# Layer 0 feed-forward: only the picked pairs of token and expert, in 127 tiles of 128 rows, gathered and fetched back by number

## The chip, the cores and the metric

One core of one Trainium2 chip runs the whole program. The metric is the device time of one execution in microseconds (us); the median of three runs of the kernel before is 7861.77 us (7859.23 to 7864.68).

The core has five engines with queues of their own, which meet only at semaphores and barriers: TensorE (PE in the profile; PEld is its loading of the stationary operand), VectorE (DVE), ScalarE (ACT), GpSimd (POOL) and SyncE (SP). DMA transfers are issued from an engine's queue and done by 16 DMA engines.

## What is computed

The program is a four-layer network on 1024 tokens of 256 features. The change is in the feed-forward of layer 0, a mixture of 64 experts of which each token uses its best 8:

```python
x = hidden_states.reshape(-1, D)                      # 1024 x 256
logits = x @ gate_w.T                                 # 64 experts
scores = softmax(logits)
topk_w, topk_ids = top_k(scores, 8)
topk_w = topk_w / (topk_w.sum(axis=-1, keepdims=True) + 1e-20)
# the 8192 pairs (token, expert), sorted by expert
g = ragged_dot(sorted_tokens, w_gate.swapaxes(1, 2), group_sizes)   # 256 -> 192
u = ragged_dot(sorted_tokens, w_up.swapaxes(1, 2), group_sizes)     # 256 -> 192
out = ragged_dot(silu(g) * u, w_down.swapaxes(1, 2), group_sizes)   # 192 -> 256
y = (unsorted.reshape(B * S, 8, D) * topk_w[..., None]).sum(axis=1)
```

Only 8 of 64 pairs of each token count; the other weights are zero. All is in float32.

## The kernel before

A stage of the program is a series of phases. A phase (the helper `phase`) opens a block in which each engine has its own list of work, and ends with a barrier of all engines.

`l0_ffn` normalises the tokens (`core.xn` by token, `core.xnT` by feature), multiplies by the gate, and picks the best 8 with VectorE: `weights[:, t, e]` is the share of expert e for the 128 tokens of group t, zero where the expert isn't picked, and `left` becomes a mask of the picks. Then it calls `sparse_experts`.

`sparse_experts` computes **every expert for every token** and lets the zero shares drop out. It takes the experts in pairs, since 2 x 192 hidden features are three full tiles of 128 rows (j = 0, 1, 2; the third holds 64 of each expert). A hardware loop (L1022) makes 16 passes, and a pass does two pairs (e = 0, 1). In a pass:

- TensorE first runs 12 units (e, j, n), n a half of the tokens: a unit is four products of 512 columns (L1054), gate and up, two steps over the features each. Then 48 products with the down weights (L1067), one for each e, j and group of 128 tokens, 256 columns wide.
- ScalarE takes silu of the gate bank (L1076), GpSimd multiplies by the shares where j is 2 (L1085), VectorE multiplies by the up bank (L1095), and at the down products adds into the residual `x_tok` (L1103, L1105), with the share as a scalar.
- SP loads the weights one pair ahead (L1032 to L1042). Every DMA of the program is issued by SP.

The shares are turned and written to `scratch_w` once, ahead of the loop (L999 to L1017).

Of the kernel before, what the change touches and what calls it, by code (L numbers as in the profile page):

```python
# [9 lines left out]
F32 = mybir.dt.float32  # L10
BF16 = mybir.dt.bfloat16
ALU = mybir.AluOpType
# [3 lines left out]
P = 128  # L16
# [917 lines left out]
def l0_ffn(core):  # L934
# [4 lines left out]
    with ExitStack() as c:  # L939
# [30 lines left out]
        sparse_experts(core, weights, E)  # L970


def sparse_experts(core, weights, E):

# [3 lines left out]
    HT3 = 3  # L978
    AHEAD = 2
    ORDER = (2, 0, 1)  # L980
    with ExitStack() as c:
        sb = core.allocator(c)
        wgu = [sb([P, CT, 2, HT3 * P]) for _ in range(AHEAD)]
        wd = [sb([P, HT3, C]) for _ in range(AHEAD)]
        shares = [sb([P, N]) for _ in range(AHEAD)]
        gs = sb([P, 3, BANK])
        h = sb([P, AHEAD, HT3, N])
        wT = sb([E, N])

        def share_loads(pair, slot):  # L990

            return [(shares[slot][64 * i:64 * i + 64, :],
                     d["scratch_w"][bass.ds(2 * pair + i, 1), :].to_broadcast([64, N])) for i in range(2)]

        with phase(core, "turned", "copied", "stored", "landed") as (block, turned, copied, stored, landed):
            @block.tensor
            def _(pe):
                for t in range(TT):
                    nc.tensor.transpose(ps[0:E, t // 4, (t % 4) * P:(t % 4 + 1) * P], weights[:, t, :],  # L999
                                        core.ident[:, :]).then_inc(turned, 1)  # L1000

            @block.scalar
            def _(act):
                for half in range(2):
                    act.wait_ge(turned, 4 * half + 4)
                    nc.scalar.copy(wT[:, half * BANK:(half + 1) * BANK], ps[0:E, half, :]).then_inc(copied, 1)

            @block.sync
            def _(sp):
                sp.dma_start(wgu[0][:, :, :, :], d["L0_ffn_wgu"][0]).then_inc(landed, 16)  # L1010
                sp.dma_start(wd[0][:, :, :], d["L0_ffn_wd"][0]).then_inc(landed, 16)
                sp.wait_ge(copied, 2)
                sp.dma_start(d["scratch_w"][0:E], wT[:, :]).then_inc(stored, 16)
                sp.dma_start(d["scratch_w"][E:E + 2], wT[0:2, :]).then_inc(stored, 16)
                sp.wait_ge(stored, 32)
                for dst, src in share_loads(0, 0):
                    sp.dma_start(dst, src).then_inc(landed, 16)  # L1017
                sp.wait_ge(landed, 64)

        UPS = 2 * HT3  # L1020
        DOWNS = 3 * TT
        with nc.Fori(0, E // (2 * AHEAD)) as q:  # L1022
            with phase(core, "wgu_b", "wd_b", "shares_b", "refilled", "up_ready", "silu_done", "shared", "h_ready",
                       "down_ready", "down_used") as (block, wgu_b, wd_b, shares_b, refilled, up_ready, silu_done,
                                                      shared, h_ready, down_ready, down_used):
                units = [(e, j, n) for e in range(AHEAD) for j in ORDER for n in range(2)]
                downs = [(e, j, t) for e in range(AHEAD) for j in ORDER for t in range(TT)]

                @block.sync
                def _(sp):  # L1030

                    sp.dma_start(wgu[1][:, :, :, :], d["L0_ffn_wgu"][AHEAD * q + 1]).then_inc(wgu_b, 16)  # L1032
                    for dst, src in share_loads(AHEAD * q + 1, 1):
                        sp.dma_start(dst, src).then_inc(shares_b, 16)
                    sp.dma_start(wd[1][:, :, :], d["L0_ffn_wd"][AHEAD * q + 1]).then_inc(wd_b, 16)
                    sp.wait_ge(up_ready, 2 * UPS)
                    sp.dma_start(wgu[0][:, :, :, :], d["L0_ffn_wgu"][AHEAD * q + 2]).then_inc(refilled, 16)
                    sp.wait_ge(shared, 2)
                    for dst, src in share_loads(AHEAD * q + 2, 0):
                        sp.dma_start(dst, src).then_inc(refilled, 16)  # L1040
                    sp.wait_ge(down_ready, DOWNS)
                    sp.dma_start(wd[0][:, :, :], d["L0_ffn_wd"][AHEAD * q + 2]).then_inc(refilled, 16)  # L1042
                    sp.wait_ge(refilled, 64)

                @block.tensor
                def _(pe):
                    for i, (e, j, n) in enumerate(units):
                        if i == UPS:
                            pe.wait_ge(wgu_b, 16)
                        if i >= 2:  # L1050
                            pe.wait_ge(h_ready, i - 1)
                        for kind in range(2):
# [6 lines left out]
                    for i, (e, j, t) in enumerate(downs):  # L1059
                        if i == 0:  # L1060
                            pe.wait_ge(h_ready, UPS)
                        if i == DOWNS:
                            pe.wait_ge(h_ready, 2 * UPS)
                            pe.wait_ge(wd_b, 16)
# [1862 lines left out]
```

## Time and profile before

| | |
|---|---|
| median of three runs | 7861.77 us |
| span of the profiled execution | 7862.4 us |
| first transfer of the experts' part to the first of the next stage | 1925.62 to 2963.49 us |
| TensorE busy in the loop, 1937.5 to 2963 us | 996.8 us of 1025.5, granted clock 1.00 |
| DMA engines busy in the loop | 18%, 53 GB/s |

The span is from the first to the last instruction of the profiled execution. Busy time is that of an engine's instructions; a group of instructions is given by its line, the engine, the operation, the tile that it writes and those that it reads, their shapes, and how many there are. The granted clock of TensorE is a share of its upper level, 2.4 GHz; 0.50 is its lower one, 1.2 GHz. A time under "idle before" is what the engine stood still ahead of an instruction, with the one that released it. An entry "SPq" is the issue of a DMA on SP's queue, not the transfer.

### The profile page before, as it was taken

The page shows a single profiled execution, that of the slowest core. Times are in us where ns is not written, and L with a number is a line of the kernel's source. Part 1 is how long each engine was busy: PE and PEld are TensorE (multiplying, and loading weights), DVE is VectorE, ACT ScalarE, POOL GpSimd, SP SyncE. Part 2 cuts the span into 40 slices and gives each one's busy share as a digit, 9 for nine tenths or more (in the row PEclk, how much of TensorE's full clock was granted, in tenths as well). Part 3 has the DMA queues.
Part 4 walks back from the last instruction along what each step waited for, and adds up shares of the span by engine and source line. Part 5 has one row for each costly group of instructions (what it writes and reads, how often), then busy time and mean ns, then how long its engine had stood idle before and what let it go on. Part 6 is the DMA issues. An engine that isn't in the chain of part 4 may idle for free. (4 is left out here: it accounts for less than half of the span.)

```text
span 7862.4 us, 107402 instructions
## 1 busy us (share of the span) xinstructions
PE 6708.1 (85%) x37050; PEld 3713.9 (47%) x37050; DVE 4566.5 (58%) x9087; ACT 3270.2 (42%) x7682; POOL 876.8 (11%) x813
## 2 busy tenths in 40 slices
PE   6889898886999996989889889687787898988887
PEld 3334343333555553545444555433332455556754
DVE  8768686656444442656567333497797544543641
ACT  2556565400111111545445311398898523542221
POOL 4222221022000002100000000210010000001110
PEclk8999998988999997999999899899998777998898
DMA  3323231100111113222221101322221100012100
GB/s 108 93 76 86 75 86 54 49 0 26 53 52 52 52 52 110 81 72 76 75 67 51 30 31 39 113 84 88 80 80 61 38 0 6 0 35 94 46 27 23
DMA packets 242846, 455.64 MB, mean 58 GB/s; under 512 B 23536, under 2 KB 164214, under 8 KB 223592
## 3 DMA queue, kind: packets, MB, share of 16 engines
q1 hardware_dynamic: 242408, 450.02, 19.2%
q8 instruction: 248, 4.06, 0.2%
q14 instruction: 190, 1.56, 0.1%
HBM read 362.63 MB, written 87.33 MB: 57 GB/s over the span
## 5 line engine op out<-in xcount | busy, mean ns | idle before, releaser
L2307 DVE TENSOR_REDUCE t<-banks 128x1 f32<-128x512 f32 x2048 | 1373.0, 690 | 368.1 <-PE banks L2190 303.7
L2395 ACT ACTIVATE t<-banks 128x1024 f32<-128x1024 f32 x1024 | 1043.4, 1024 | 783.4 <-PE banks L2219 778.6
L2190 PE MATMUL banks<-t 96*128 96x512 bf16 x2048 | 799.1, 395 | 204.0 <-PEq L64 87.2
L2633 ACT ACTIVATE t<-banks,t 128x256 f32<-128x256 f32 x2048 | 938.2, 523 | 77.0 <-DVE t L2570 57.3
L1054 PE MATMUL banks<-xn_feat,t 128*128 128x512 f32 x1536 | 665.3, 594 | 37.6 <-PEq L64 37.6
L2570 DVE TENSOR_REDUCE t<-banks 128x4 f32<-128x1024 f32 x512 | 623.8, 1219 | 99.5 <-PE banks L2516 58.9
L2236 PE MATMUL banks<-t 128*17 128x256 f32 x8192 | 642.6, 386 | 20.7 <-ACT t L2395 17.5
L2219 PE MATMUL banks<-t 97*128 97x256 bf16 x4096 | 649.9, 273 | 0.0
L2219 PEld LDWEIGHTS banks<-t 97*128 97x128 bf16 x4096 | 390.0, 98 | 256.3 <-issue 111.4
L2190 PEld LDWEIGHTS banks<-t 96*128 96x128 bf16 x2048 | 198.5, 97 | 655.8 <-DVE t L2307 337.5
L2633 ACT ACTIVATION_READ_ACCUMULATOR t<-banks,t 128x1 f32 x2048 | 503.4, 256 | 0.0
L1054 PEld LDWEIGHTS banks<-xn_feat,t 128*128 128x128 f32 x1536 | 291.3, 190 | 404.8 <-issue 404.8
L1095 DVE TENSOR_TENSOR t<-t,banks 128x512 f32<-128x512 f32 x192 | 132.1, 688 | 576.4 <-PE banks L1054 342.4
L2529 PE MATMUL banks<-t 128*17 128x256 f32 x4096 | 329.1, 407 | 155.6 <-DVE t L2581 103.9
L2516 PE MATMUL banks<-t 96*128 96x256 bf16 x2048 | 330.1, 287 | 104.6 <-issue 43.5
L2516 PEld LDWEIGHTS banks<-t 96*128 96x128 bf16 x2048 | 185.6, 103 | 321.3 <-ACT t L2633 155.2
L1067 PE MATMUL banks<-t 128*128 128x256 f32 x1536 | 334.1, 379 | 0.0
L1076 ACT ACTIVATE t<-banks 128x512 f32<-128x512 f32 x192 | 114.6, 597 | 516.1 <-PE banks L1054 516.1
L1998 PE MATMUL banks<-t 128*128 128x512 f32 x576 | 319.3, 639 | 9.5 <-issue 7.0
L2021 PE MATMUL banks<-t 128*128 128x256 f32 x1152 | 317.3, 398 | 1.1 <-DVE t L2066 1.1
L1450 ACT ACTIVATE t<-banks,t 128x256 f32<-128x256 f32 (+1 forms) x384 | 171.5, 452 | 342.3 <-DVE t L1416 342.3
L1067 PEld LDWEIGHTS banks<-t 128*128 128x128 f32 x1536 | 291.8, 190 | 46.5 <-issue 7.7
(389 smaller groups left out, 10209.7 us busy)
## 6 DMA issues: line engine op xcount, KB each, us to landing
scratch_k<-t SPq DMA_DIRECT2D x192, 384.0 KB, 14.5
t<-scratch_k SPq DMA_DIRECT2D x192, 384.0 KB
t<-in_ctxT SPq DMA_DIRECT2D x128, 512.0 KB, 15.4
t<-scratch_k SPq DMA_DIRECT2D x192, 256.0 KB
t<-in_L_ffn_wgu SPq DMA_DIRECT2D x33, 768.0 KB
t<-scratch_k SPq DMA_DIRECT2D x192, 128.0 KB
t<-in_L_ffn_w SPq DMA_DIRECT2D x18, 1024.0 KB
t<-scratch_w SPq DMA_DIRECT2D x66, 256.0 KB
```

The source lines that it names most:

```text
L1054: mm = nc.tensor.matmul(ps[:, 2 * (i % 2) + kind, :], wgu[e][:, k, kind, j * P:(j + 1) * P], core.xnT[:, k, n * BANK:(n + 1) * BANK], star ...
L1067: nc.tensor.matmul(ps[:, 4 + i % 4, 0:C], h[:, e, j, t * P:(t + 1) * P], wd[e][:, j, :], start=True, stop=True).then_inc(down_ready, 1)
L1998: mm = self.core.nc.tensor.matmul(self.out, self.w[:, k, f * P:(f + 1) * P], self.ctx[:, c % 2, k, :], start=k == 0, stop=k == CT - 1)
L2190: mm = nc.tensor.matmul(ps[:, 4 + g % 2, :], qstack[0:SHIFT, h, t * P:(t + 1) * P], kstack[0:SHIFT, h % 3, kc * KC:(kc + 1) * KC], start=T ...
L2219: mm = nc.tensor.matmul(out, kstack[:, h % 3, kt * P:(kt + 1) * P], qstack[:, h, :], start=True, stop=True, skip_group_check=bool(near))
L2236: mm = nc.tensor.matmul(ps[PART * j:PART * j + VW, OUT, 0:T], v[:, 4 * e + j, h, :], p[:, i % 3, j * T:(j + 1) * T], start=e == 0, stop=e ...
L2307: nc.vector.tensor_reduce(gm[:, h % 2, g // NK, g % NK:g % NK + 1], ps[:, 4 + g % 2, :], AX.X, ALU.max).then_inc(max_done, 1)
L2395: nc.scalar.activation(p[:, i % 3, :].rearrange("p (b t) -> p b t", b=2), ps[:, 2 * (i % 2):2 * (i % 2) + 2, :], ACT.Exp).then_inc(exp_don ...
L2516: mm = nc.tensor.matmul(ps[:, 2 * (i % 3) + j // 2, (j % 2) * T:(j % 2 + 1) * T], kstack[0:SHIFT, h % 3, kt * P:(kt + 1) * P], qstack[0:SH ...
L2529: mm = nc.tensor.matmul(ps[PART * j:PART * j + VW, OUT, 0:T], scaled[:, i % SL, j, :], p[:, i % SL, j * T:(j + 1) * T], start=e == 0, stop ...
L2570: nc.vector.tensor_reduce(nm[:, i % 4, :], ps[:, 2 * (i % 3):2 * (i % 3) + 2, :].rearrange("p b (j t) -> p (b j) t", j=2), AX.X, ALU.max, ...
L2633: nc.scalar.activation(p[:, i % SL, j * T:(j + 1) * T], ps[:, 2 * (i % 3) + j // 2, (j % 2) * T:(j % 2 + 1) * T], ACT.Exp, bias=nm[:, i % ...
```

## The change

`sparse_experts` and its loop go. `routed_experts` takes their place, with two phases and no hardware loop.

**First phase: numbering.** From the mask, two products on TensorE (L1030, L1031) and a chain on VectorE give each picked pair a slot: experts lie one behind the other, each rounded up to whole tiles of 128 slots, so 8192/128 + 63 = 127 tiles are enough for any picks. `table` holds the expert of each tile. SP writes the normalised tokens to `scratch_tok`, and zeros to `scratch_slots`. GpSimd then issues 64 indirect scatters (L1023), one for each of 8 groups of tokens and 8 picks: 128 token numbers of 4 bytes each go to their slots. SP reads the slots back, TensorE turns them (L1036), and `token[:, i]` is the list of 128 token numbers of tile i.

**Second phase: tiles and fetching back.** For each of 127 tiles GpSimd gathers 128 rows of 1 KB by number (fetch, L1098), TensorE turns them (`turn`, L1125), multiplies by gate and up in one product of 384 columns in two steps (`up`, L1135), turns the hidden rows (`turn_h`, L1144) and multiplies by the down weights (`down`, L1153). ScalarE copies the turned rows, takes silu, and copies the result `y`; VectorE multiplies by up and copies the turned hidden rows. GpSimd stores `y` to `scratch_made` (L1108). SP reads the tile's expert number into a register (L1087) and loads that expert's weights in one transfer (L1090, 128 rows of 5 KB). There are four buffers for rows, four for weights and three for y. Behind the last tile GpSimd issues 64 indirect gathers (L1114), which fetch back each pair's row by its slot, eight in flight, and VectorE adds them into `x_tok` with the pair's share.

GpSimd's queue before, one pass of the loop:

```order
L1022 UNCONDITIONAL_BRANCH
L1078 UNCONDITIONAL_BRANCH
L1085 TENSOR_TENSOR t<-t 128x512 x4
L61 UNCONDITIONAL_BRANCH
L63 ISA
L1022 REGISTER_ALU
L1022 COMPARE_AND_BRANCH
```

GpSimd's queue now, from the scatters to the first tiles (`scratch_tok` holds the tokens, `scratch_made` the results):

```order
L1023 DMA scratch_slots<-t 16384x1 x64
L61 UNCONDITIONAL_BRANCH
L63 ISA
L1093 UNCONDITIONAL_BRANCH
L1098 DMA t<-scratch_tok,t 128x256 x4
L1108 DMA scratch_made<-t 128x256
L1098 DMA t<-scratch_tok,t 128x256
L1108 DMA scratch_made<-t 128x256
```

Gather and store now alternate to the end of the tiles, and each store waits for its `y`; the next gather stands behind it in the same queue.

TensorE's queue before, one pass of the loop:

```order
L1022 UNCONDITIONAL_BRANCH
L1045 UNCONDITIONAL_BRANCH
L1054 MATMUL banks<-xn_feat,t 128x512 x48
L1067 MATMUL banks<-t 128x256 x48
L61 UNCONDITIONAL_BRANCH
L1022 REGISTER_ALU
L1022 COMPARE_AND_BRANCH
```

TensorE's queue now, from the start of the tiles until the pattern of four steps is reached:

```order
L1125 MATMUL banks<-ident,t 128x128 x4
L1135 MATMUL banks<-t 128x384 x2
L1125 MATMUL banks<-ident,t 128x128 x2
L1135 MATMUL banks<-t 128x384 x2
L1144 MATMUL banks<-ident,t 96x128 x2
L1125 MATMUL banks<-ident,t 128x128 x2
L1153 MATMUL banks<-t 128x256 x2
L1135 MATMUL banks<-t 128x384 x2
L1144 MATMUL banks<-ident,t 96x128 x2
```

The 96 products of a pass are replaced by rounds of eight: the turn of tile i+1, the down product of tile i-2, the up product of tile i and the turn of the hidden rows of tile i-1.

The diff, cut to its core:

```diff
-        sparse_experts(core, weights, E)
+        routed_experts(core, s, left, weights, E)
...
+    F, PICK = 192, 8
+    FH = F // 2
+    TILES = N * PICK // P + E - 1
+    XS, WS, YS, GS = 4, 4, 3, 8
...
+            @block.sync
+            def _(sp):
...
+                sp.dma_start(tokens.rearrange("(t p) c -> p t c", p=P), core.xn[:, :, :]).then_inc(kept, 16)
+                sp.wait_ge(blank, 1)
+                sp.dma_start(slots.rearrange("(i p) o -> i (p o)", p=P), held[:, :]).then_inc(cleared, 16)
+                sp.wait_ge(placed, 16 * len(pairs))
+                sp.dma_start(held[:, :], slots.rearrange("(i p) o -> i (p o)", p=P)).then_inc(read_back, 16)
...
+                for t, k in pairs:
+                    nc.gpsimd.indirect_dma_start(
+                        out=slots, out_offset=bass.IndirectOffsetOnAxis(ap=slot[:, t, k:k + 1], axis=0),
+                        in_=number[:, t:t + 1], in_offset=None).then_inc(placed, 16)
...
+            @block.sync
+            def _(sp):
+                for i in range(TILES):
+                    e = sp.value_load(table[0:1, i:i + 1], min_val=0, max_val=E - 1)
+                    if i >= WS:
+                        sp.wait_ge(down_ready, i - WS + 1)
+                    sp.dma_start(w[i % WS][:, :], d["L0_ffn_w"][bass.ds(e, 1)].rearrange("o p n -> (o p) n")
+                                 ).then_inc(w_in[i % WS], 16)
...
+                def fetch(i):
+                    if i >= XS:
+                        pool.wait_ge(turned, i - XS + 1)
+                    nc.gpsimd.indirect_dma_start(
+                        out=rows[:, i % XS, :], out_offset=None, in_=tokens,
+                        in_offset=bass.IndirectOffsetOnAxis(ap=token[:, i:i + 1], axis=0)).then_inc(rows_in[i % XS], 16)
+
+                for i in range(XS - 1):
+                    fetch(i)
+                for i in range(TILES):
+                    if i + XS - 1 < TILES:
+                        fetch(i + XS - 1)
+                    pool.wait_ge(y_ready, i + 1)
+                    nc.gpsimd.dma_start(made_rows[i * P:(i + 1) * P, :], y[:, i % YS, :]).then_inc(kept[i % YS], 16)
+                for s in range(YS):
+                    pool.wait_ge(kept[s], 16 * len(range(s, TILES, YS)))
+                for j, (t, k) in enumerate(pairs):
+                    if j >= GS:
+                        pool.wait_ge(added, j - GS + 1)
+                    nc.gpsimd.indirect_dma_start(
+                        out=got[:, j % GS, :], out_offset=None, in_=made_rows,
+                        in_offset=bass.IndirectOffsetOnAxis(ap=slot[:, t, k:k + 1], axis=0)).then_inc(got_in[j % GS], 16)
...
+                turn(0)
+                for i in range(TILES + 2):
+                    if i + 1 < TILES:
+                        turn(i + 1)
+                    if 0 <= i - 2 < TILES:
+                        down(i - 2)
+                    if i < TILES:
+                        up(i)
+                    if 0 <= i - 1 < TILES:
+                        turn_h(i - 1)
...
+                copy_rows(0)
+                for i in range(TILES + 2):
+                    if i + 1 < TILES:
+                        copy_rows(i + 1)
+                    if 0 <= i - 2 < TILES:
+                        j = i - 2
+                        act.wait_ge(down_ready, j + 1)
+                        if j >= YS:
+                            act.wait_ge(kept[j % YS], 16 * (j // YS))
+                        nc.scalar.copy(y[:, j % YS, :], ps[:, 6 + j % 2, 0:C]).then_inc(y_ready, 1)
...
+                for j, (t, k) in enumerate(pairs):
+                    dve.wait_ge(got_in[j % GS], 16 * (j // GS + 1))
+                    if k >= 1:
+                        dve.wait_ge(added, j)
+                    nc.vector.scalar_tensor_tensor(out=core.x[:, t, :], in0=got[:, j % GS, :], scalar=share[:, k, t:t + 1],
+                                                   in1=core.x[:, t, :], op0=ALU.mult, op1=ALU.add).then_inc(added, 1)
```

## Rows read from the trace of the kernel before

**Rows 1.** The page: the span, and busy time, share and instructions by engine.

```profile
span 7862.4 us, 107402 instructions
PE 6708.1 (85%) x37050; PEld 3713.9 (47%) x37050; DVE 4566.5 (58%) x9087; ACT 3270.2 (42%) x7682; POOL 876.8 (11%) x813
```

**Rows 2.** Timeline (start, length, engine, line, what): first transfers of this stage and the next.

```profile
1925.62 0.34 SPq L1010 DMA_DIRECT2D t<-in_L_ffn_wgu  x1
...
2963.49 0.34 SPq L86 DMA_DIRECT2D t<-in_L_xattn_rel_bias  x1
```

**Rows 3.** Busy time by stretch: start:end, length, engines, granted clock, DMA share, GB/s.

```profile
core 0: us, PE busy (x) PEld busy (x) DVE busy (x) ACT busy (x) POOL busy (x), PEclk, DMA share, GB/s
1937.50:2963.00 1025.50, 996.80 (x3072) 583.05 (x3072) 455.31 (x960) 135.15 (x208) 80.94 (x64) 1.00 0.18 53
```

**Rows 4.** Groups of instructions: busy us, mean ns | idle before.

```profile
L1054 PE MATMUL banks<-xn_feat,t 128*128 128x512 f32 x1536 | 665.3, 594 | 37.6 <-PEq L64 37.6
L1067 PE MATMUL banks<-t 128*128 128x256 f32 x1536 | 334.1, 379 | 0.0
L1105 DVE SCALAR_TENSOR_TENSOR x_tok<-banks,t,x_tok 128x256 f32<-128x256 f32 x512 | 221.9, 483 | 4.8 <-PE banks L1067 0.3
```

**Rows 5.** Timeline, TensorE in the first pass of the loop.

```profile
1937.48 43.29 PE L1054 MATMUL banks<-xn_feat,t 128*128 128x512 f32 x96 [9.93 <-PEq L64]
...
1989.67 11.82 PE L1067 MATMUL banks<-t 128*128 128x256 f32 x54
```

**Rows 6.** Timeline ahead of the loop: products of 256 columns, then transposes.

```profile
1888.14 9.76 PE L207 MATMUL banks<-t 128*128 128x256 f32 x32 [24.23 <-PEq L64]
1890.22 0.42 DVE L224 TENSOR_TENSOR x_tok<-banks,x_tok 128x256 f32<-128x256 f32 x1 [2.79 <-PE banks L207]
1891.93 0.42 DVE L224 TENSOR_TENSOR x_tok<-banks,x_tok 128x256 f32<-128x256 f32 x1 [1.28 <-PE banks L207]
1893.62 0.42 DVE L224 TENSOR_TENSOR x_tok<-banks,x_tok 128x256 f32<-128x256 f32 x1 [1.27 <-PE banks L207]
1894.48 0.42 DVE L224 TENSOR_TENSOR x_tok<-banks,x_tok 128x256 f32<-128x256 f32 x1 [0.44 <-PE banks L207]
...
1903.52 3.68 PE L150 MATMUL banks<-ident,xn_tok 128*128 128x128 f32 x16 [5.62 <-DVE xn_tok L127]
```

**Rows 7.** One line's instructions: ns least/median/most, first and last start.

```profile
L2372 ACT COPY t<-banks x128: 366/367/372, 253.7 to 4363.0; 128x256 f32<-128x256 f32 x128
```

**Rows 8.** Timeline, ScalarE's activation and GpSimd's operation that waits for it.

```profile
1941.27 0.60 ACT L1076 ACTIVATE t<-banks 128x512 f32<-128x512 f32 x1 [2.33 <-PE banks L1054]
...
1941.95 1.27 POOL L1085 TENSOR_TENSOR t<-t 128x512 f32<-128x512 f32 x1 [96.25 <-ACT t L1076]
```

**Rows 9.** Busy time by stretch, two stretches in which TensorE pauses.

```profile
560.00:580.00 20.00, 9.24 (x15) 2.58 (x16) 6.55 (x11) 2.81 (x4) 0.22 (x1) 0.52 0.52 133
3780.00:3800.00 20.00, 12.56 (x38) 4.99 (x39) 11.60 (x20) 2.45 (x3) 1.76 (x2) 0.72 0.43 130
```

**Rows 10.** Two lines' DMA issues on SP: ns least/median/most.

```profile
L1032 SPq DMA_DIRECT2D t<-in_L_ffn_wgu x16: 332/333/376, 1937.6 to 2899.8; - x16
...
L2749 SPq DMA_DIRECT2D t<-scratch_bias x3: 393/1943/5833, 2971.2 to 2973.7; - x3
```

**Rows 11.** Groups of instructions, GpSimd.

```profile
L1085 POOL TENSOR_TENSOR t<-t 128x512 f32<-128x512 f32 x64 | 80.9, 1265 | 1001.1 <-ACT t L1076 1001.1
```

**Rows 12.** Timeline, SP: stores, and the issues that wait until they have landed.

```profile
1928.20 0.54 SPq L1013 DMA_DIRECT2D scratch_w<-t  x1
1928.78 0.44 SPq L1014 DMA_DIRECT2D scratch_w<-t  x1
1931.71 1.15 SPq L1017 DMA_DIRECT2D t<-scratch_w  x2
...
2969.66 0.32 SPq L2744 DMA_DIRECT2D scratch_bias<-t  x1
2971.23 8.26 SPq L2749 DMA_DIRECT2D t<-scratch_bias  x3
```

**Rows 13.** Timeline, VectorE in the picking: short steps, a wide one, eight maxima.

```profile
1918.60 0.20 DVE L955 RECIPROCAL t<-t 128x8 f32<-128x8 f32 x1
1918.84 0.69 DVE L956 TENSOR_TENSOR t<-t 128x512 f32<-128x512 f32 x1
1919.57 1.11 DVE L895 MAX8 t<-t 128x8 f32<-128x64 f32 x8
```

**Rows 14.** Busy time by stretch: loading weights, then storing the output in rows of 1 KB.

```profile
7042.00:7046.00 4.00, 0.00 (x0) 0.00 (x0) 0.00 (x0) 0.00 (x0) 0.00 (x0) 0.50 1.03 400
7859.00:7860.00 1.00, 0.00 (x0) 0.00 (x0) 0.00 (x0) 0.00 (x0) 0.00 (x0) 0.96 1.03 345
```

**Rows 15.** The page: DMA issues of the stage's weights, how many and KB each.

```profile
t<-in_L_ffn_wgu SPq DMA_DIRECT2D x33, 768.0 KB
...
t<-in_L_ffn_wd SPq DMA_DIRECT2D x33, 384.0 KB
```

More of the change, by code:

```diff
@@ L995, in sparse_experts @@
-        with phase(core, "turned", "copied", "stored", "landed") as (block, turned, copied, stored, landed):
+        below, column, expert = sb([P, P]), sb([P, 1]), sb([P, 1])
+        number, held = sb([P, TT]), sb([P, P])
+        token = sb([P, P], mybir.dt.uint32)
+        table = sb([1, P], mybir.dt.int32)
+        total, run, place = sb([P, TT, E]), sb([P, TT, E]), sb([P, TT, E])
+        ones, count, last, base, over = (sb([P, E]) for _ in range(5))
+        top, share = sb([P, TT, PICK]), sb([P, PICK, TT])
@@ new lines, in routed_experts, with _ @@
+        slot = sb([P, TT, PICK], mybir.dt.uint32)
+        same = sb([P, 2, TT, E])
+        w = [sb([P, CT * 2 * F + 2 * C]) for _ in range(WS)]
+        rows, rowsT = sb([P, XS, C]), sb([P, 2, CT, P])
+        gate_h, h, hT = sb([P, 2, F]), sb([P, 2, F]), sb([FH, 2, 2, P])
+        y, got = sb([P, YS, C]), sb([P, GS, C])
+        pairs = [(t, k) for t in range(TT) for k in range(PICK)]
+        with phase(core, "landed", "counted", "w", "expert_done", "expert_row", "blank", "cleared", "kept", "numbered",
+                   "placed", "read_back", "held_turned") as (
+                block, landed, counted, w_, expert_done, expert_row, blank, cleared, kept, numbered, placed, read_back,
+                held_turned):
+            @block.sync
+            def _(sp):
+                sp.dma_start(below[:, :], d["c_below"]).then_inc(landed, 16)
+                sp.dma_start(column[:, :], d["c_column"]).then_inc(landed, 16)
+                sp.dma_start(number[:, :], d["c_number"]).then_inc(landed, 16)
+                sp.dma_start(tokens.rearrange("(t p) c -> p t c", p=P), core.xn[:, :, :]).then_inc(kept, 16)
[3 more added lines that the diff above has]
+                sp.dma_start(held[:, :], slots.rearrange("(i p) o -> i (p o)", p=P)).then_inc(read_back, 16)
+                sp.wait_ge(kept, 16)
+            @block.gpsimd
+            def _(pool):
+                nc.gpsimd.memset(held[:, :], 0.0).then_inc(blank, 1)
+                pool.wait_ge(landed, 48)
+                pool.wait_ge(cleared, 16)
+                pool.wait_ge(numbered, 1)
+                for t, k in pairs:
+                    nc.gpsimd.indirect_dma_start(
+                        out=slots, out_offset=bass.IndirectOffsetOnAxis(ap=slot[:, t, k:k + 1], axis=0),
+                        in_=number[:, t:t + 1], in_offset=None).then_inc(placed, 16)
@@ L996, in _ @@
             @block.tensor
             def _(pe):
-                for t in range(TT):
-                    nc.tensor.transpose(ps[0:E, t // 4, (t % 4) * P:(t % 4 + 1) * P], weights[:, t, :],
-                                        core.ident[:, :]).then_inc(turned, 1)
+                pe.wait_ge(landed, 48)
+                nc.tensor.matmul(ps[:, 0, :], core.ones[:, :], mask[:, :, :], start=True, stop=True).then_inc(counted, 1)
+                nc.tensor.matmul(ps[:, 1, :], below[:, :], mask[:, :, :], start=True, stop=True).then_inc(counted, 1)
@@ L1002, in _ @@
             @block.scalar
             def _(act):
[L1004 to L1018, printed above, removed]
```

235 lines of the change are left out of this document (135 added, 100 removed).

## Prediction

> **What bounds the kernel now.** I began with the page: the span is 7862.4 us and TensorE is busy for 85% of it [rows 1]. The median of the timed runs is 7861.77 us, so span and median can stand for one another, and every sum below is made against 7862.4. Next I looked for the stage that the diff touches. Its first transfer is issued at 1925.62 us and the first of the next stage at 2963.49 us [rows 2]; all that the diff removes or adds lies between, 1037.9 us. Then the table of busy time by stretch: from 1937.5 to 2963 us TensorE is busy 996.8 of 1025.5 us at a granted clock of 1.00, VectorE 455, ScalarE 135, GpSimd 81, and the DMA engines 18% of it [rows 3]. TensorE bounds the stage. Two lines fill it with 1536 rows each [rows 4]: 96 of each in a pass, where the code has 48, so **a product in float32 is two rows** and a transpose one. A row of 512 columns takes some 0.43 us (96 in 43.29, with the clock rising at first), one of 256 columns 0.22 (54 in 11.82) [rows 5]. Nobody else is late: ScalarE needs 0.60 us [rows 8] of a unit's eight rows, 3.4 us.
>
> **What goes.** All 1037.9 us, and nothing later was hidden under them, since the next stage begins behind a barrier of all engines.
>
> **The arithmetic that comes.** A tile needs two transposes of 128 columns, two products of 384, two transposes onto 96 rows, and two products of 256. Two products of 256 take 1.71 us at the low clock (four rows, from 1890.22 to 1891.93) and 0.86 at the high one (1893.62 to 1894.48); a transpose 0.23 us at the low one (16 in 3.68) [rows 6]. At the high clock a tile is 0.23 + 1.29 + 0.23 + 0.86 = 2.61 us, 331 us for 127; twice that at the low one. Whoever stops here expects the stage to shrink to a third or two thirds. I don't, because of the order in which GpSimd issues.
>
> **The loop through GpSimd's queue.** GpSimd issues fetch(i+3), waits for y(i), issues store(i), then fetch(i+4). TensorE runs turn(i+4), then down(i+1). So fetch(i+4) stands behind y(i), which needs down(i); and down(i+1), which y(i+1) needs, stands behind turn(i+4), which needs fetch(i+4) to have landed. The four row buffers don't open this: y trails the turn by three tiles. Each tile costs one closed round:
> turn and down, 1.09 us at the high clock. At a clock of 0.72 they take 1.51, and I add 0.30 until the next engine sees the result (at the low clock 0.37: 2.08 us from the first group's start to its add, less 1.71 [rows 6]): 1.81 us;
> ScalarE's copy of a 128x256 bank, 0.37 us [rows 7];
> two hand-overs of 0.08 us (ScalarE ends at 1941.87, GpSimd starts at 1941.95) [rows 8]: 0.16 us, so 2.34 up to here;
> S, the issue of the store on GpSimd; G, the issue of a gather there; L, from the end of that issue until the rows have landed.
> The clock: where TensorE was busy for 63% of a stretch it was 0.72, where it was busy for 46% it was 0.52 [rows 9]. At 0.72 its 2.61 us become 3.6, which is 58% of the round that comes out below.
>
> S, G and L are what the trace does not show: every DMA of the kernel before is issued by SP. **G and S from both sides:** SP's issue of a 128-row transfer takes 0.33 us, and its dearest kind 1.94 us in the middle [rows 10]. A gain below zero is excluded, since the instructions are new. GpSimd is programmed, so the nearest row is its own: an operation over 512 columns takes 1.27 us [rows 11]. I take that for G, which has 128 numbers to read besides, and for S the middle between 0.33 and 1.27, 0.8 us. **L:** a 32 KB store has landed 1.25 us after its issue ended (2969.98 to 2971.23), stores of 256 KB 2.5 us after (1929.22 to 1931.71) [rows 12]. I take the middle, 1.85 us, for 128 KB in rows of 1 KB with other transfers in flight.
>
> The round is then 2.34 + 0.8 + 1.27 + 1.85 = 6.26 us. The Trainium skill, DMA: Bandwidth & Descriptors, section Anatomy of one DMA, fits a transfer issued by GpSimd with 2.0 us plus its bytes at 436 GB/s, which gives, as an estimate, 2.3 us for issue and landing of 128 KB together; no row here shows such a transfer, and with it the round would be 5.44 us and the whole 7709 us.
>
> **The two other new series.** 64 scatters before the tiles and 64 gathers behind them, one after the other on GpSimd: 128 x 1.27 = 163 us. VectorE's 64 additions of 0.48 us [rows 4] hide under the gathers.
>
> **The rest, 53 us.** Numbering 21: loads 3, two products of 512 columns at the low clock 3.8, VectorE's chain of some 21 short steps of 0.2, three of 0.69 and eight maxima in 1.11 [rows 13] 7.6, landing of the last scatter, reading back, turning and the barrier 6.6. From the first gather to y(0) 14: two gathers 4.4 and three passes of TensorE. The last three tiles 11, the last store 3, the end 4. These are estimates from the rows named.
>
> **What hides.** The weights are 655 KB a tile, 83 MB in place of 39 (33 issues of 768 KB and of 384 KB [rows 15]). With four buffers tile i+4's start when down(i) ends, two rounds ahead of use. At 400 GB/s one takes 1.64 us, and rows and results, in pieces of 1 KB at 345 GB/s, 0.76 us [rows 14]: 2.4 us of a round of 6.26. Were the round to come down, this cover would be gone at 2.4 us, and TensorE's 2.61 would come just before. SP's loading of a tile's expert number has no row; it runs beside the round and costs nothing below some 5 us. When SP waits for down(i-4), only the next weights are queued behind it. VectorE's 24 steps for the shares, 17 us, lie at the start of the tiles, mostly under the first gathers.
>
> **Sum.** 53 + 163 + 123 x 6.26 (770) = 986 us against 1037.9: 52 us less, **7810 us**. With G, S and L at their lower ends (0.33, 0.33, 1.25) and the high clock the round is 3.73 and the sum 554: 7378 us. At the upper ends (1.94, 1.94, 2.5) and the low clock it is 9.45 and 1463: 8287 us.
>
> **Rivals.**
> Dear descriptors, and slower. GpSimd's issue is the bound, with 382 transfers, 255 of them indirect. The sum breaks even at G = S = 1.25 us, or at G = 1.48 with my S. At 1.94 it is 53 + 248 + 123 x 8.07 = 1294 us, **8118 us**. For: an engine that needs 1.27 us for a plain operation, and my G lies 0.2 us below the point. Against: SP does it in 0.33 us.
> The weights in the gather's way, and slower. Both are released by down(i), the weights at once and the gather some 2.5 us later, on the same DMA engines. If all 1.64 us of the weights come on top of L, the round is 7.9: 53 + 163 + 972 = 1188, **8012 us**. Against: the weights should be about through when the gather starts.
> A quicker round. S at 0.33 and L at 1.25: 5.19 us, 53 + 163 + 638 = 854, **7678 us**. For: the rows of 0.33 and 1.25 us, which are SP's.
> The four buffers do what they say, and my loop isn't there. The round is TensorE's 2.61 us: 53 + 163 + 321 = 537, **7361 us**. Against: the order of two queues, which is in the code.
> The clock alone moves less (turn, down and the drain are 1.09 + 0.20 us at the high level, 2.17 + 0.37 at the low one): all high 7746 us, all low 7900, both inside the forecast's own range.
>
> **Chances.** The forecast, with G from 1.0 to 1.6 us and any clock, 7730 to 7910 us: 0.46. Dear descriptors 0.20, weights in the way 0.12, a quicker round 0.17, no loop 0.05. About 0.2% (16 us) is what a measurement of this kernel tells from no change. Of the forecast's 0.46 some 0.08 lie within that and 0.06 above: faster 0.32 + 0.17 + 0.05 = 0.54, same 0.08, slower 0.06 + 0.20 + 0.12 = 0.38. Cases of both signs hold most of it, so the forecast's own range, 7730 to 7910, stands beside the range for 8 in 10: from 7650, which leaves out the missing loop and the quickest rounds, to 8200, short of all three upper ends together.
>
> **What would show it.** GpSimd's rows of gathers and stores give G and S directly. In the tiles one turn should follow the next by about 6.3 us, TensorE's long wait should be ahead of the turn and for the rows' DMA, GpSimd's ahead of the store and for ScalarE's copy, and the clock about 0.7. The scatters and the last gathers should each take 64 x G. I am wrong on the loop if TensorE waits at the 384-column products for weights, or if the rows of tile i+4 land while y(i) is still to come; wrong on sizes if G lies outside 1.0 to 1.6 us.

## The result and the profile after

The changed kernel takes 7915.31 us, median of 20 runs, against 7861.99 us for 20 runs of the kernel before beside it: a ratio of 1.0063, 95% interval 1.0053 to 1.0073. It is **slower by 0.63%**, where 7810 us was forecast. The profiled execution spans 7919.3 us. The page, to be set beside [rows 1]:

```profile
span 7919.3 us, 103665 instructions
PE 6278.0 (79%) x35501; PEld 3466.5 (44%) x35501; DVE 4249.7 (54%) x8502; ACT 3270.9 (41%) x7854; POOL 1114.6 (14%) x1132
```

TensorE is busy 430 us less and the program is longer. The stage's edges, from the timeline (start, length, engine, line, what), answer [rows 2]; between them the last gather and the last addition:

```profile
1934.47 0.34 SPq L1006 DMA_DIRECT2D t<-in_c_below  x1
...
3022.90 0.95 POOL L1114 DMA_INDIRECT t<-scratch_made,t  x1 [0.30 <-issue]
...
3025.60 0.48 DVE L1224 SCALAR_TENSOR_TENSOR x_tok<-t,x_tok 128x256 f32<-128x256 f32 x1 [0.66 <-DMA t<-scratch_made,t]
3033.41 0.35 SPq L86 DMA_DIRECT2D t<-in_L_xattn_rel_bias  x1
```

The stage takes 3033.41 - 1934.47 = 1098.9 us in place of 1037.9: 61 us more. The rest of the program differs by -4 us (the stage begins 8.9 us later, what follows it is 13 us shorter); that was not followed up.

Busy time of the tiles' stretch (columns as in [rows 3]) and the waits from 2040 to 2940 us (engine, line, what was waited for: total us, times, longest):

```profile
2038.00:2944.00 906.00, 556.78 (x1524) 336.56 (x1524) 102.91 (x278) 137.70 (x382) 196.44 (x254) 0.71 0.40 129
```

```profile
POOL scratch_made L1108 <- ACT t L1186: 663.4, 126, 15.5
...
PE banks L1125 <- DMA t<-scratch_tok,t: 340.6, 125, 6.4
```

Nothing is full: TensorE is busy 61% at a clock of 0.71, the DMA engines 40%. GpSimd waits for `y` ahead of each store, TensorE for the rows ahead of each turn, as the forecast said it would look. One round in the timeline, from turn to turn:

```profile
2299.15 0.69 PE L1125 MATMUL banks<-ident,t 128*128 128x128 f32 x2 [3.43 <-DMA t<-scratch_tok,t]
...
2299.63 1.92 PE L1153 MATMUL banks<-t 96*128 96x256 f32 x4
...
2301.59 0.37 ACT L1186 COPY t<-banks 128x256 f32<-128x256 f32 x1 [1.33 <-PE banks L1153]
2301.72 0.33 SPq L1090 DMA_DIRECT2D t<-in_L_ffn_w  x1
...
2302.25 0.57 POOL L1108 DMA_DIRECT2D scratch_made<-t  x1 [5.48 <-ACT t L1186]
...
2303.13 0.96 POOL L1098 DMA_INDIRECT t<-scratch_tok,t  x1 [0.30 <-issue]
...
2306.84 0.44 PE L1125 MATMUL banks<-ident,t 128*128 128x128 f32 x2 [2.31 <-DMA t<-scratch_tok,t]
...
2307.12 1.03 PE L1153 MATMUL banks<-t 96*128 96x256 f32 x4
```

Read it downwards: turn and down product until the copy starts, 2.44 us (at the low clock; the next round's down product takes 1.03 us in place of 1.92); the copy 0.37; 0.29 until GpSimd starts; the store's issue 0.57; a gap of 0.31; the gather's issue 0.96; and 2.75 us until the rows have landed and the next turn begins. Averaged over 122 rounds, beside the forecast:

| part of a round, us | forecast | measured mean (10% to 90%) |
|---|---|---|
| turn and down, until the copy starts | 1.81 + 0.08 | 1.87 (1.34 to 2.44) |
| copy of y | 0.37 | 0.37 |
| hand-over to GpSimd | 0.08 | 0.30 |
| store, and the gap behind it | 0.8 | 0.58 + 0.34 |
| gather's issue (with its gap in the forecast) | 1.27 | 0.97 |
| L, end of that issue to the turn | 1.85 | **2.67** (2.26 to 3.09) |
| round | 6.26 | 7.10; by the stores too (2058.85 to 2931.99 us, 123 rounds) |

The expectations below call the round 7.04: they divide the 122 rounds up to 2924.36 us by 123.

The weights of tile i+4 are released ahead of its gather: here SP's issue starts at 2301.72 us, GpSimd's gather at 2303.13. The page's row of them (how many, KB each, median us from issue to landing):

```profile
t<-in_L_ffn_w SPq DMA_DIRECT2D x127, 640.0 KB, 4.1
```

So they are still landing when the gather's issue ends, and land on average 1.7 us after it.

GpSimd's groups by line, whole execution (busy us, mean ns of one | idle before):

```profile
L1098 POOL DMA_INDIRECT t<-scratch_tok,t x127 | 123.3, 971 | 50.8 <-issue 43.1 <-POOLq L64 7.8
...
L1108 POOL DMA_DIRECT2D scratch_made<-t x127 | 73.2, 576 | 664.7 <-ACT t L1186 664.7
...
L1023 POOL DMA_INDIRECT scratch_slots<-t x64 | 61.5, 961 | 34.2 <-issue 19.2 <-DVE t L1065 14.9
...
L1114 POOL DMA_INDIRECT t<-scratch_made,t x64 | 60.6, 947 | 20.9 <-issue 18.6 <-DMA scratch_made<-t 1.7 <-DVE x_tok L1224 0.6
```

Each is followed by 0.30 us in which the queue does nothing that the trace shows, so the scatters follow one another in 1.26 us and the gathers of the end in 1.25.

### The profile page after: what moved, and what is told of

It reads as the page before. It is cut to its first block and busy times, and to the rows that moved or that the text cites. A ratio compares the mean times of both kernels' runs of the same rounds, so it can differ in the third digit from the quotient of the medians.

```text
span 7919.3 us, 103665 instructions
## 1 busy us (share of the span) xinstructions
PE 6278.0 (79%) x35501; PEld 3466.5 (44%) x35501; DVE 4249.7 (54%) x8502; ACT 3270.9 (41%) x7854; POOL 1114.6 (14%) x1132
## 5 line engine op out<-in xcount | busy, mean ns | idle before, releaser
L2513 ACT ACTIVATE t<-banks 128x1024 f32<-128x1024 f32 x1024 | 1043.5, 1024 | 789.6 <-PE banks L2337 784.7
L1210 DVE TENSOR_TENSOR t<-banks,t 128x192 f32<-128x192 f32 x127 | 45.3, 357 | 796.5 <-ACT t L1191 796.5
L2221 POOL CAST t<-t 128x512 bf16<-128x512 f32 x144 | 87.8, 609 | 1868.7 <-DVE t L2196 1868.7
L1125 PE MATMUL banks<-ident,t 128*128 128x128 f32 x254 | 69.6, 365 | 340.6 <-DMA t<-scratch_tok,t 340.6
L2139 PE MATMUL banks<-t 128*128 128x256 f32 x1152 | 318.2, 399 | 1.1 <-DVE t L2184 1.1
L1135 PE MATMUL banks<-t 128*128 128x384 f32 x508 | 303.1, 743 | 0.0
L1534 DVE TENSOR_REDUCE t<-banks 128x1 f32<-128x256 f32 (+1 forms) x384 | 136.4, 397 | 275.7 <-PE banks L1670 154.5
L2354 PEld LDWEIGHTS banks<-t 128*17 128x17 f32 x8192 | 136.3, 95 | 314.5 <-issue 254.8
```

Of the source, the lines that this page charges most:

```text
L1135: mm = nc.tensor.matmul(ps[:, 2 + i % 2, 0:2 * F], rowsT[:, i % 2, k, :], up_w(i, k), start=k == 0, stop=k == CT - 1)
L2139: mm = nc.tensor.matmul(self.v_out[:, t * C:(t + 1) * C], self.ctx[:, c % 2, k, (2 * f + t) * P:(2 * f + t + 1) * P], self.w_v[:, k, :], s ...
L2354: mm = nc.tensor.matmul(ps[PART * j:PART * j + VW, OUT, 0:T], v[:, 4 * e + j, h, :], p[:, i % 3, j * T:(j + 1) * T], start=e == 0, stop=e ...
L2513: nc.scalar.activation(p[:, i % 3, :].rearrange("p (b t) -> p b t", b=2), ps[:, 2 * (i % 2):2 * (i % 2) + 2, :], ACT.Exp).then_inc(exp_don ...
```

## The experiments

The open points after this reading were two. Is the round really closed by the order in GpSimd's queue, or do four buffers simply not cover a slow gather? And why do rows of a tile need 2.67 us to land, where the nearest rows said 1.25 to 2.5?

**The weights' part in L.** Only the first four tiles' weights are loaded, and used by all.

```diff
-                for i in range(TILES):
+                for i in range(WS):
                     e = sp.value_load(table[0:1, i:i + 1], min_val=0, max_val=E - 1)
...
-                    pe.wait_ge(w_in[i % WS], 16 * (i // WS + 1))
+                    pe.wait_ge(w_in[i % WS], 16)
```

> The changed kernel, with the weights of the first four tiles loaded and used for all 127 (the other 123 transfers of 640 KB are left out, so the rows of most tiles meet another expert's weights). What it separates: why a gather's rows land 2.67 us after its issue ended in the tiles and some 1.9 us after it in the fetching back. If the weights' transfers, which down(i) releases just ahead of the gather, are in its way: the landing falls to about 1.9 us, the round from 7.04 to about 6.2, and the time by 123 x 0.8 = some 95 us, to about 7815. If the 2.67 us are the gather's own (or the store's doing): the round stays at 7.0 and the time at 7911, give or take 15.

Measured: 7907.5 us, ratio 1.0053 (1.0036 to 1.0070). L fell from 2.67 to 2.24 us, little over half of what the theory wanted, and the time hardly moved: turn and down rose from 1.87 to 2.14 us, at a clock of 0.66 in the tiles in place of 0.72 (2100 to 2880 us in both). So the 83 MB of weights cost 0.43 us of L, and the slower turn and down took more than half of it back: the round is 6.95 us. Something else still held L above 1.85.

**More row buffers.** `XS` is 5, then 8, with semaphores for them.

```diff
-    XS, WS, YS, GS = 4, 4, 3, 8
+    XS, WS, YS, GS = 5, 4, 3, 8
```

> The changed kernel with five row buffers in place of four, so that GpSimd issues fetch(i+5) right behind store(i). Closed-loop theory: the same round of 7 us now spans two tiles, 3.5 to 3.8 us a tile, and the time falls by some 123 x 3.4 = 400 to 430 us, to about 7480 to 7510. Rival, that the tiles are bound by how much GpSimd, the DMA engines or TensorE have to do for a tile: nothing changes, 7911.

> The changed kernel with eight row buffers. Closed-loop theory: the round spans five tiles and is no longer what is late; the next bound is the DMA engines, busy 40% of 7.1 us or 2.84 us a tile, or TensorE's 2.61 us at the high clock: 3.0 to 3.3 us a tile and 7380 to 7430 us, at a granted clock near 0.9. If the loop isn't the cause: 7911. Between 5 and 8 buffers little should be gained.

Measured: 7512.8 us with five (3 us above the expected span of times), ratio 0.9546 (0.9530 to 0.9562), and 7487.2 us with eight, 0.9519 (0.9503 to 0.9535). One more buffer of 128 rows is worth 400 us. Busy time of a stretch of the tiles, with five:

```profile
2100.00:2380.00 280.00, 222.91 (x902) 142.24 (x901) 51.34 (x150) 80.58 (x225) 115.84 (x150) 0.99 0.80 247
```

With one more gather ahead, fetch(i+5) stands behind y(i): turn(i+4), which y(i+1) waits behind, no longer needs the gather that y(i) has just let go. The clock comes up to 0.99 by itself. With eight, the expectation of 7380 to 7430 us was missed: a tile takes 3.55 us (79 in 280), and TensorE now waits at the down product for VectorE's copy of the turned hidden rows:

```profile
PE banks L1153 <- DVE t L1217: 55.6, 79, 0.7
```

**The gather ahead of the store**, four buffers as before: fetch(i+4) is issued when y(i) is there, and store(i) behind it. This takes the store's issue out of the round.

```diff
-                for i in range(XS - 1):
+                for i in range(XS):
                     fetch(i)
...
-                    if i + XS - 1 < TILES:
-                        fetch(i + XS - 1)
                     pool.wait_ge(y_ready, i + 1)
+                    if i + XS < TILES:
+                        fetch(i + XS)
                     nc.gpsimd.dma_start(made_rows[i * P:(i + 1) * P, :], y[:, i % YS, :]).then_inc(kept[i % YS], 16)
```

> The changed kernel with GpSimd's two issues of a round in the other order: wait for y(i), fetch(i+4), then store(i). Four buffers as before. Closed-loop theory: the store's issue and the gap behind it, 0.58 + 0.30 us, leave the loop, and so does what its data costs the gather: the round falls from 7.04 to about 6.1, the time by 108 to 125 us to about 7790 to 7800. If only the number of issues on GpSimd counts: 7911.

Measured: 7886.8 us, ratio 1.0025 (1.0014 to 1.0036), 90 us above the expectation. The 0.92 us did leave the round, but L rose by 0.34 to 3.01 us and turn and down by 0.32 to 2.19 at a clock of 0.66. The rise of L fits a gather that starts sooner behind the weights that down(i) released: in this trace they land 2.4 us after the gather's issue has ended, where it was 1.7. No run tested it. The round is 6.82 us.

**TensorE kept at work in the wait**: 20 products of 128 columns a round, in bfloat16 and read by nobody, at the end of each of TensorE's rounds.

```diff
+                    if 1 <= i and i + 2 < TILES:
+                        for _ in range(20):
+                            nc.tensor.matmul(ps[:, i % 2, 0:P], core.identb[:, :], core.identb[:, :],
+                                             start=True, stop=True)
```

> The changed kernel, with 20 products of 128 columns in bfloat16 that nobody reads, put into TensorE's pause behind turn_h in each round (they go to a bank that is free until the next turn). They take some 1.1 us at the high clock and 2.1 us at the low one, and the pause ahead of the turn is 2.3 us and more. If the low clock costs the round 0.5 us (from the start of the turn to the end of the next copy 1.87 us in the mean, 1.34 in its quickest tenth): the granted clock of the tiles rises from 0.71 to over 0.9, the round falls from 7.04 to about 6.5, and the time by some 60 us to about 7850. If the clock isn't limiting, or the products only delay the turn: 7911 or more.

Measured: 7885.9 us, ratio 1.0030 (1.0012 to 1.0047). Busy time from 2100 to 2880 us:

```profile
2100.00:2880.00 780.00, 519.38 (x3609) 390.54 (x3607) 77.34 (x226) 120.88 (x338) 174.73 (x226) 0.89 0.41 134
```

That is 36 us above the expectation. At 0.89 turn and down take 1.57 us, 0.30 less; L is 0.11 longer; the round is 6.91 us. The clock is worth about 0.2 us of a round, and doesn't explain the loss.

**The store's data.** As the first experiment, and a store writes 4 of 256 columns (the others of `scratch_made` are filled beforehand).

```diff
-                    nc.gpsimd.dma_start(made_rows[i * P:(i + 1) * P, :], y[:, i % YS, :]).then_inc(kept[i % YS], 16)
+                    nc.gpsimd.dma_start(made_rows[i * P:(i + 1) * P, 0:4], y[:, i % YS, 0:4]).then_inc(kept[i % YS], 16)
```

> The kernel with the weights loaded once, and besides each tile's store cut to 4 of 256 columns, so that it has as many pieces but 2 KB in place of 128 KB; scratch_made is filled from the tokens during the scatters, so that the fetching back reads something (the output is not the reference's, and the first phase may take longer; the round is what is read). If the store's data hold up the gather behind it: the landing, 2.24 us with the weights loaded once, falls to about 1.8 us, what the gathers of the fetching back show. If it is the gather's own time from this part of memory: 2.24 us stays.

Measured: 7889.9 us, a single run; L 2.24 us, unchanged. The bytes of the store are not in the gather's way.

**Rows that hold no pair.** The answer came from a count and not from a row. The tiles have 16,256 slots for 8192 pairs, and `scratch_slots` is zeroed, so that every slot without a pair names token 0. For these inputs 95 tiles hold a pair; the last 32 hold none, and such a gather reads one row of 1 KB 128 times. In the first experiment's trace L goes with the number of pairs in the tile (correlation -0.97): full tiles 1.82 us (30 tiles, 1.76 to 1.92), tiles of 33 to 64 pairs 2.29, empty ones 2.73 (31 tiles, 2.61 to 2.99). A full and an empty one there, gather and turn:

```profile
2169.20 0.97 POOL L1098 DMA_INDIRECT t<-scratch_tok,t  x1 [0.30 <-issue]
...
2171.97 0.60 PE L1125 MATMUL banks<-ident,t 128*128 128x128 f32 x2 [2.85 <-DMA t<-scratch_tok,t]
...
2763.82 0.98 POOL L1098 DMA_INDIRECT t<-scratch_tok,t  x1 [0.30 <-issue]
2767.49 0.69 PE L1125 MATMUL banks<-ident,t 128*128 128x128 f32 x2 [3.75 <-DMA t<-scratch_tok,t]
```

From the end of the issue 1.80 us, and 2.69. To test it, a slot without a pair was given a token number of its own within its tile, once without and once with the weights:

```diff
+                sp.dma_start(held[:, :], d["c_fill"]).then_inc(blank, 16)
-                sp.wait_ge(blank, 1)
+                sp.wait_ge(blank, 16)
-                nc.gpsimd.memset(held[:, :], 0.0).then_inc(blank, 1)
...
+    o["c_fill"] = (7 * np.arange(P)[:, None] + np.arange(P)[None, :]).astype(np.float32)
```

> As e1_weights_once (the weights of the first four tiles are loaded once and reused, so most products use another expert's weights), and in addition the slots that hold no pair name token 7*i+p (tile i, row p) in place of token 0. Only 8192 of the 16256 slots hold a pair, and all others name row 0. Theory (128 reads of one and the same row of 1 KB land later): L, from the end of a gather's issue to the turn, falls from the 2.24 us of e1_weights_once to some 1.82 us and is the same for full and empty tiles; since the clock gives some back, the round falls from 6.94 to 6.6-6.8 us and the time from 7907 to 7865-7890 us. Rival (L is short where a tile is full for another reason, such as its place in the list): L 2.24 us, 7907 us.

> The changed kernel with one edit: slots that hold no pair name token 7*i+p in place of token 0. All tiles are computed as before, nothing is left out. Theory (repeated reads of one row): L from 2.67 to 2.25 us, round from 7.04 to 6.65-6.85 us with the clock's give-back, time 7870-7895 us, within 0.4% of the kernel before. Rival (padding rows cost nothing): L 2.67 us, time 7913-7919 us.

Measured: without weights 7842.4 us, ratio 0.9980 (0.9966 to 0.9994), a round of 6.45 us, both below the expectation; with them 7890.0 us, 1.0042 (1.0028 to 1.0056). Without weights L is 1.81 us (10% to 90%: 1.74 to 1.87), for full and empty tiles alike. An empty tile there:

```profile
2768.49 0.96 POOL L1098 DMA_INDIRECT t<-scratch_tok,t  x1 [0.30 <-issue]
...
2771.23 0.69 PE L1125 MATMUL banks<-ident,t 128*128 128x128 f32 x2 [1.34 <-DMA t<-scratch_tok,t]
```

1.78 us, at nearly the same place where it was 2.69. With the weights L is 2.42 us and not the 2.25 expected, the round 6.88. The four runs make a table of the mean L, in us:

| | weights loaded once | weights of each tile |
|---|---|---|
| slots without a pair name their own rows | 1.81 | 2.42 |
| they all name row 0 | 2.24 | 2.67 |

Either cause alone adds 0.43 (row 0) or 0.61 (weights); both together add 0.86, less than their sum.

**Fewer tiles.** 95 in place of 127, with `scratch_made` as much smaller.

```diff
-    TILES = N * PICK // P + E - 1
+    TILES = 95
```

> The changed kernel with 95 tiles in place of 127: for these inputs the 64 experts' pairs fill 95 tiles, the last 32 hold no pair. It computes the whole result for these inputs, but wouldn't be enough for every choice of pairs. Theory (every tile costs one round of 7.0-7.4 us, the empty ones the longest): 225-240 us less, 7675-7690 us, 2.3% below the kernel before. Rival (the empty tiles are cheap, since their expert's weights and their one row are read again and again): at 5.5-6 us each 175-190 us less, 7725-7740 us.

Measured: 7682.2 us, ratio 0.9776 (0.9762 to 0.9790). By the spans (7919.3 and 7682.7) the 32 empty tiles cost 7.39 us each. In the changed kernel's own trace the rounds that end with an empty tile's rows take 7.53 us, the others 6.94: a tile without work is no cheaper, it is the dearest. The 95 tiles are those of these inputs only.

**The queue alone.** The last run leaves four buffers and takes the store out of GpSimd's queue: SP issues it.

```diff
+            def store(sp, i):
+                sp.wait_ge(y_ready, i + 1)
+                sp.dma_start(made_rows[i * P:(i + 1) * P, :], y[:, i % YS, :]).then_inc(kept[i % YS], 16)
...
                     sp.dma_start(w[i % WS][:, :], d["L0_ffn_w"][bass.ds(e, 1)].rearrange("o p n -> (o p) n")
                                  ).then_inc(w_in[i % WS], 16)
+                    if i >= WS:
+                        store(sp, i - WS)
+                for i in range(TILES - WS, TILES):
+                    store(sp, i)
...
-                    pool.wait_ge(y_ready, i + 1)
-                    nc.gpsimd.dma_start(made_rows[i * P:(i + 1) * P, :], y[:, i % YS, :]).then_inc(kept[i % YS], 16)
```

> The changed kernel with one edit: SP, not GpSimd, issues the stores of y (each behind the weights of four tiles later); four row buffers, all work and all tile sizes as before. Theory (the round is closed by GpSimd's queue, in which the next gather stands behind the store and so behind y): GpSimd has nothing but gathers in the tiles, each needs only the turn of four tiles earlier, the closed round is gone with four buffers too, and a tile costs what it cost with five (3.7 us): 7480-7520 us. Rival (it was the number of buffers that mattered in the runs with five and eight, not the order of the queue): GpSimd saves S and its gap, 0.9 us of a round, and the clock gives some back, 7800-7890 us.

Measured: 7478.8 us, ratio 0.9511 (0.9495 to 0.9527), 1 us below the expected span of times. Busy time and waits in a stretch of the tiles (L1106 is the gather here, L1131 the turn, L1159 the down product, L1223 the copy of the turned hidden rows):

```profile
2100.00:2380.00 280.00, 224.71 (x944) 150.83 (x942) 53.95 (x158) 84.80 (x237) 73.64 (x79) 1.00 0.86 258
```

```profile
POOL t L1106 <- PE banks L1131: 207.1, 79, 2.6
...
PE banks L1159 <- DVE t L1223: 54.8, 78, 0.7
```

GpSimd waits only for the turn that frees a buffer, TensorE no longer for rows, and a tile takes 3.55 us as with eight buffers. With the same four buffers, the same bytes and the same row 0, the place of one store in a queue is worth 436 us. SP's issue is also shorter than GpSimd's, but taking all of it out of the round had brought only 28 us in the run with the gather first, and five buffers brought 402 us with the store still on GpSimd. What these two large gains share is that the gather which the next turn needs no longer stands behind the newest y. **The round was the queue's.**

**A version that beats both.** Eight buffers, TensorE's order changed to turn(i+1), down(i-2), turn_h(i-1), up(i), and VectorE's copy of the turned hidden rows ahead of its product for the next tile (TensorE's part of the edit):

```diff
                     if 0 <= i - 2 < TILES:
                         down(i - 2)
-                    if i < TILES:
-                        up(i)
                     if 0 <= i - 1 < TILES:
                         turn_h(i - 1)
+                    if i < TILES:
+                        up(i)
```

> Eight row buffers as in the run at 7487 us, and the steps of TensorE's round in another order: turn, down, turn of the hidden rows, up (VectorE copies the turned hidden rows of tile i-1 before it multiplies those of tile i), so that VectorE's copy lies beside the up product rather than between turn_h and down. At 7487 us a tile takes 3.55 us, at a clock of 1.00, with TensorE busy 80% and waiting 0.7 us a tile for that copy, and the DMA engines busy 85%. If TensorE's chain is the bound: 3.0 us a tile, the DMA engines' 0.85 x 3.55, and about 7420 us. If the DMA engines are already the bound: 7487, give or take 10.

> As e7_rows_8_order (eight row buffers, TensorE's order changed, VectorE's copy of the turned rows first), and the slots that hold no pair name token 7*i+p. Theory (with eight buffers the landing of a gather is hidden, so L is worth nothing there): 7395-7410 us. Rival (DMA engines, busy for 0.91 of the time, are the bound, and the repeated row holds them up): up to 0.4 us for each of 127 tiles, 7355-7385 us.

Measured: 7407.6 us, ratio 0.9425 (0.9409 to 0.9441). With the row numbers spread as well it is 7402.5 us, 0.9422 (0.9409 to 0.9435): the times don't tell the two apart, as expected if deep buffers hide L. That nothing of it is left isn't shown: in the one trace of each, from 2100 to 2380 us, a tile took 3.08 us without the spread rows and 2.89 with them. A stretch of the first of the two:

```profile
2100.00:2380.00 280.00, 252.71 (x1096) 169.79 (x1095) 70.80 (x182) 88.32 (x273) 140.24 (x182) 0.99 0.91 298
```

A tile takes 280/91 = 3.1 us, TensorE is busy 90% and the DMA engines 91%: now two things are nearly full.

## Why the prediction was wrong

Its direction was wrong, and its mechanism right; the time fell inside the range of 7650 to 8200 us, 5 us above the forecast's own range of 7730 to 7910.

- **The stage and its bound before**: right. All 1037.9 us went, and nothing came back in their place but the new stage.
- **The closed round through GpSimd's queue**: right, part by part in the trace, and shown by the runs with more buffers and with the store on SP. The rival without a loop, 7361 us, is 47 us below what the kernel does once the loop is opened and TensorE's order mended.
- **Turn and down, the copy, the clock**: right (1.87 for 1.89, 0.37 for 0.37, 0.71 for 0.72).
- **G**: right in its cadence, 1.27 forecast and 1.26 measured, but by luck: its row [rows 11] is of a product over 512 columns, and what was measured is 0.97 us of issue and 0.30 ahead of it. S with its gap is 0.92 for 0.8. In the round, where the last gap doesn't count, issuing costs 1.89 in place of 2.07 us. So "dear descriptors", the likeliest way to a slower kernel in the forecast, is not what happened. The scatters (1949.64 to 2030.35 us) and last gathers (2944.04 to 3023.85) take 160.5 us for 163.
- **L: the step that failed**, "I take the middle, 1.85 us, for 128 KB in rows of 1 KB with other transfers in flight". It measured 2.67, outside the 1.25 to 2.5 that I gave it. 0.82 us x 123 rounds = 101 us, where the forecast's margin was 52. I also read [rows 12] wrongly: the store whose issue ends at 1929.22 us has 8 KB, two rows of 1024 numbers. That of 256 KB is the one ahead of it, whose issue ends at 1928.74 us, 2.97 us before the wait does. The middle of 1.25 and 2.97 is 2.11 us, 32 us more in the sum and still a gain of 20; none of these rows is of a gather. Without the weights and without row 0 L is 1.81 us: the value was that of a gather that shares nothing with others. In that run the sign is the forecast's, though the gain is 14 us and not 52, since turn and down take 2.09 us there. I set the weights' effect at nothing because they "should be about through when the gather starts"; they take 4.1 us to land, not 1.64, and cost 0.43 to 0.61 us of L, a quarter to over a third of the 1.64 us that the rival put on it. And I didn't ask which rows the lists name: that half the slots are padding stood in the diff (127 x 128 slots, 8192 pairs, a list of zeros), and I counted the padding as arithmetic only.
- **The hand-over to GpSimd**: 0.30 us where [rows 8] showed 0.08. That row is of an operation on data; ahead of a DMA issue in the tiles GpSimd takes 0.30 whether it waits or not. 0.22 x 123 = 27 us. That issuing came out 22 us cheaper hid most of this, which is luck.
- **The rest**: 65 us where 53 were forecast. Numbering took 23 for 21 (its 7.6 us for VectorE's chain add up to 7.4 from the rows named). The first y came 20.7 us after the first gather, and not 14, since VectorE's steps for the shares are not "mostly under the first gathers": the product for tile 0, whose gate was there at 2049.12, stands behind them until 2054.72 (timeline):

```profile
2048.79 0.33 ACT L1191 ACTIVATE t<-banks 128x192 f32<-128x192 f32 x1 [0.89 <-PE banks L1135]
...
2054.12 0.69 DVE L1204 TENSOR_REDUCE t<-t 128x8 f32<-128x512 f32 x1
2054.72 0.61 DVE L1210 TENSOR_TENSOR t<-banks,t 128x192 f32<-128x192 f32 x2
```

  The last three tiles and stores took 12.1 for 14 (2931.99 to 2944.04 us), the end 9.6 for 4.
- **The sum**: 65 + 160.5 + 873 = 1099 us against 986 forecast: 103 from the round (L +101, hand-over +27, issuing -22, turn and down -2, each rounded), 12 from the rest, -2 from the two series.

The Trainium skill, DMA: Bandwidth & Descriptors, section Anatomy of one DMA, fits 2.0 us plus bytes at 436 GB/s, an estimate of 2.3 us for issue and landing of 128 KB. The last gather shown above takes 0.95 us of issue and lands 1.75 us later, 2.7 us; without weights and row 0 a tile's gather takes 0.97 + 1.81 = 2.8, and in the kernel 3.6. The measurements decide: the fit is 0.4 to 0.5 us low for an undisturbed gather here and 1.3 us low for these.

What stays open is the clock. In the runs that shortened the closed round turn and down became longer, except where TensorE was given other work: 1.87 us in the changed kernel, 1.91 with spread rows, 2.14 with the weights loaded once, 2.09 with both, 2.19 with the gather first. So of the 0.86 us that L lost in the run with both, the round kept 0.65. That they run at either level is in the rows (a down product of 1.92 and of 1.03 us, above); what chooses the level, no run here settles. The 13 us that the program gains behind the stage are open too.

## What to carry to other kernels

Before counting what a stage's engines save, follow one buffer round through every queue that it passes: here a store that waited for the newest result stood ahead of the next gather, and moving it to another queue, or one more buffer, was worth seven to eight times what the change had lost. Where a forecast's margin is smaller than the spread of one unshown term times its count (0.42 us of a round here, for an L that its rows leave open by 1.2 us, and by 1.7 when read rightly), the sign is not known, and an experiment on that term is due before the kernel is written. Look at the data of an index list and not only at its length: padding that names one row is neither free nor cheap.

## What the runs showed of the hardware

- 128 reads of one row of 1 KB land later than 128 reads of different rows: 2.73 us in empty tiles against 1.82 in full ones, and 1.79 in the empty ones once their rows differ.
- GpSimd's issue of an indirect transfer of 128 rows took 0.95 to 0.97 us, with or without other traffic and for pieces of 4 bytes and of 1 KB alike, a direct one 0.58; 0.30 us pass ahead of each.
- Between VectorE's last addition (3026.08 us) and the next stage's first transfer 7.3 us pass, where it was 0.9 in the kernel before. Both ends are the same barrier; GpSimd's queue held DMAs this time. That alone isn't enough: the numbering phase, with 64 scatters in the same queue, ended 0.8 us after VectorE's last instruction (2036.69 to 2037.47 us). Over the runs it was 4.7 to 7.5 us. The cause is open.
- TensorE's clock, 0.71 in the tiles of the changed kernel, came up to 0.99 and 1.00 once the round was opened, without any change to its own work.
